# Value projection of two heads at once in float32r, and an early first normalisation

### What does this kernel compute?

```python
q = rmsnorm(x @ wq.T + bq, gq).reshape(B, L, 16, 128)
k = rmsnorm(x @ wk.T + bk, gk).reshape(B, L, 16, 128)
v = (x @ wv.T + bv).reshape(B, L, 16, 128)
# 16 sequence shifts of k and v, 5 channel rolls of q mixed by w_mix
k_sh, v_sh = k[:, idx], v[:, idx]
scores = einsum('cblhd,bslhd->blhsc', q_all, k_sh) * scale
attn = softmax(einsum('blhsc,c->blhs', scores, w_mix[0]))
out = einsum('blhs,bslhd->blhd', attn, v_sh).reshape(B, L, 2048) @ wo.T + bo
x = x + ga * out
h = layernorm(x) * (1 + cb) + sb          # then the feed-forward:
gu = h @ ternary(w_gate_up).T
y = rmsnorm(silu(gate) * up) @ ternary(w_proj).T
```

### Which lines change?

Heads go in pairs (8 iterations of 8 units; a pair runs batch by batch, head by head). Each unit projects values of both heads for one half of the next batch, in three float32r passes. Weights of the odd head have landing and staging tiles of their own, values lie in what was `hTf`, which this loop no longer reads, and VectorE makes the keys after its copy of the probabilities. The last unit takes the statistics of batch 0, GpSimd and ScalarE normalise it before the barrier, and the last block starts with its transposes; the last two lots of ternary weights are transposed behind its first projection.

```diff
-        def project_v(h, b, u):
-            reach(pe, s_wv, h + 1)
-            reach(pe, s_v0, u)
-            for t in range(T):
-                c = slice(b * S + t * P, b * S + (t + 1) * P)
+        def project_v(p, b, half, k):
+            reach(pe, s_wv, 2 * (p + 1))
+            reach(pe, s_v0, k)
+            for i in range(2):
+                c = slice(b * S + (2 * half + i) * P, b * S + (2 * half + i + 1) * P)
                 for kt in range(KT):
-                    mm = pe.matmul(ps[:, bpv, t * P:(t + 1) * P], hTf[:, kt, c], wvb[:, kt * P:(kt + 1) * P],
-                                   start=kt == 0, stop=kt == KT - 1)
+                    mm = three_pass(pe, ps[:, bpv, 2 * i * P:2 * (i + 1) * P], (hTh[:, kt, c], hTl[:, kt, c]),
+                                    (wvh[:, kt, :], wvl[:, kt, :]), kt == 0, kt == KT - 1)
             mm.then_inc(s_pv, 1)
...
+        project(0, 0, 0, 0, bpq, 0, s_pq, s_q)
+        mix(0, 1)
+        project(0, 0, 0, 0, bpk, 1, s_pk, s_k)
+        project_v(0, 0, 0, 0)
+        project_v(0, 0, 1, 1)
+        reach(pe, s_mixed, 2)
+        over(nc.tensor, N, lambda p: [step(p, b, r) for b, r in order])
...
     @block.scalar
...
+            if b < B - 1 or more:
+                v_raw(u + 2)
+            if j > 5 and more:
+                stage(p + 1, j - 6)
             reach(act, s_outp, 2 * u)
             reach(act, s_attn, u + 1)
             act.copy(yh[:], ps[:, bat, :]).then_inc(s_y, 1)
-            if b == B - 2 and not is_last(h, N):
-                stage_v(h + 1)
-                stage(h + 1)
+            if j == 5 and more:
+                stage_v(p + 1)
...
+        act.wait_ge(s_nm, 1)
+        for t in range(T):
+            act.activation(acc[:, t, :], x[:, t, :], ACT.Identity, bias=nm[:, t:t + 1], scale=rl[:, t:t + 1]).then_inc(s_xn, 1)
+        act.activation(warm[:], cn[:, CO:CO + 1], ACT.Sigmoid)
...
     @block.vector
...
-            if not last:
-                q_out(h if b < B - 1 else h + 1, (b + 1) % B, u + 1)
-                k_out((b + 1) % B, u + 1)
+            if j < 7 or more:
+                q_out(p if j < 7 else p + 1, 1 - r, u + 1)
             reach(dve, s_attn, u)
             reach(dve, s_tr, 2 * u + 2)
             dve.tensor_copy(pT[:, T:2 * T, :].rearrange("p j n -> p (j n)"), ps[:, bs + 1, :]).then_inc(s_pTd, 1)
-
+            if j < 7 or more:
+                k_out((b + r) % B, 1 - r, u + 1)
+            else:
+                statistics_first()
...
     @block.gpsimd
...
+        def stage_v(p):
+            for r in range(2):
+                c = slice(r * P, (r + 1) * P)
+                reach(pool, s_wvh, 4 * p + r + 1)
+                pool.tensor_tensor(wvl[:, :, c], land[r][:, 2 * D:3 * D].rearrange("p (k n) -> p k n", k=KT),
+                                   wvh[:, :, c].bitcast(F32), ALU.subtract).then_inc(s_wv, 1)
...
 def ffn1(nc, g, ctx, block):
...
+        to_features(0)
         pe.wait_ge(s_id, 1)
-        ternary(0, 1, 2, 3, 4, 5)
-        to_features(0)
+        ternary(0, 1, 2, 3)
         pe.wait_ge(s_ca, 2)
         pe.wait_ge(s_cd, 2)
         for n in range(len(units) + 2):
             if n < len(units):
                 project(n)
-            if n == 1:
+            if n == 0:
+                ternary(4, 5)
+            if n == 3:
                 pe.wait_ge(s_ca, 4)
```

More of the change, by code:

```diff
@@ L1600, in shifted_attention @@
     hTf, hTh, hTl, acc, rbk, rr = g["hTf"], g["hTh"], g["hTl"], g["acc"], g["rb"], g["rrms"]
-    land, oland, cols, tland = g["first1"]
+    land_even, oland, cols, tland = g["first1"]
+    land = (land_even, g["land_odd"])
     roll, mixed_first = g["roll"], g["gate_w_then_mixed"]
[L1604 to L1607, removed]
+    rolls = mixed_first[:, 1, 0:P]
+    wqm = (mixed_first[:, 0, :], sb("wq_mixed_odd", [P, D])[:])
+    bqk = (mixed_first[:, 1, P:P + 2], sb("bq_bk_odd", [P, 2])[:])
+    bqm = (mixed_first[:, 1, P + 2:P + 3], sb("bq_mixed_odd", [P, 1])[:])
+    even = [w[:].rearrange("p k n -> p (k n)") for w in g["gate_w"]]
+    sb("w_lead", [P, 16])
+    wh, wl = ((even[i], sb("w_odd_" + n, [P, 2 * D], F32R)[:]) for i, n in enumerate(("hi", "lo")))
+    wh, wl = tuple(wh), tuple(wl)
+    wvh = sb("wv_hi", [P, KT, 2 * P], F32R)
+    wvl = sb("wv_lo", [P, KT, 2 * P], F32R)
+    bv = sb("bv", [P, 2 * P])
     mark = sb("mark", [P, T])
-    woh = sb("wo_hi", [P, D], F32R)
-    wol = sb("wo_lo", [P, D], F32R)
+    woh = sb("wo_hi", [P, 2, D], F32R)
+    wol = sb("wo_lo", [P, 2, D], F32R)
     qT = sb("qT", [P, S])
     kx = sb("kT_wrapped", [P, P + S + NEXT])
-    v0 = sb("v_raw", [P, T, P])
-    v = sb("v", [P, 2, T, P])
-    vh = sb("v_from_half", [P, 2, T, P])
+    v0 = sb("v_raw", [P, 2, 2 * P])
+    v, vh = (hTf[:, k, :].rearrange("p (n t d) -> p n t d", n=2, t=T) for k in range(2))
     Sm = sb("masked_scores", [P, T, KEYS])
@@ L1644, in shifted_attention @@
              "t_landed t_bf16_done t_parts_done t_summed t_scaled t_compared t_step sq_zeroed x_biased x_gained x_done").split()])
-    N = H1
+    st, mv, vl, ng, rl, nm = g["norm3"]
+    s_st, s_mv, s_vl, s_ng, s_rl, s_nm, s_xn = g["s_norm3"]
+    warm = sb("sigmoid_table", [P, 1])
+    N = H1 // 2
     x, BR = g["x"], g["BR"]
-    MIX = 2
+    order = [(b, r) for b in range(B) for r in range(2)]
     def score_tile(t):
@@ L1656, in _ @@
     def _(sp):
[L1657 to L1669, removed]
@@ L1671, in step @@
-        def step(h, last=False):
-            from_half(1, 4 * h + 1)
-            if not last:
-                reach(sp, s_wo, h + 1)
[L1675 to L1690, removed]
+        def by_pair(n):
+            w = a[n]
+            return w.rearrange("(p r) n -> p r n", r=2) if len(w.shape) == 2 else w.rearrange("(p r) m n -> p r m n", r=2)
+        def weights(p):
+            for r in range(2):
+                h = 2 * p + r
+                reach(sp, s_w, 2 * (h - 1))
+                sp.dma_start(land[r][:, 0:3 * D], by_pair("w1")[p, r]).then_inc(s_wl, 16)
+                sp.dma_start(land[r][:, 3 * D:], by_pair("rows1")[p, r].partition_broadcast(P)).then_inc(s_wl, 16)
@@ new lines, in from_half @@
+        def from_half(b, half, k):
+            reach(sp, s_v, k + 1)
+            n, s_vh, t = b % 2, (s_vh0, s_vh1)[b % 2], slice(2 * half, 2 * half + 2)
+            sp.dma_start(vh[0:HALF, n, t], v[HALF:P, n, t]).then_inc(s_vh, 16)
+            if half:
+                sp.dma_start(vh[HALF:P, n, 1:T - 1], v[0:HALF, n, 2:T]).then_inc(s_vh, 16)
+                sp.dma_start(vh[HALF:P, n, T - 1], v[0:HALF, n, 0]).then_inc(s_vh, 16)
+            else:
+                sp.dma_start(vh[HALF:P, n, 0], v[0:HALF, n, 1]).then_inc(s_vh, 16)
@@ new lines, in step @@
+        def step(p, b, r):
+            j = 2 * b + r
+            q = 2 * p + j // 4
+            if j == 0 and not is_last(p, N):
+                weights(p + 1)
+            if j < 2 and not (is_last(p, N) and r):
+                h = 2 * p + r
+                reach(sp, s_wo, h + 1)
+                sp.dma_start(oland[:], by_pair("wo1")[p + r, 1 - r]).then_inc(s_ol, 16)
+            if j % 4 == 2 and not (is_last(p, N) and j > 4):
+                reach(sp, s_tw, q + 1)
+                i = j // 4
+                sp.dma_start(tland[:].rearrange("p g n -> p (g n)"), by_pair("w_ffn1")[p + i, 1 - i]).then_inc(s_tl, 16)
+            if not (is_last(p, N) and b == B - 1):
+                from_half((b + 1) % B, r, 8 * p + j + 2)
@@ L1692, in _ @@
+        from_half(0, 0, 0)
+        from_half(0, 1, 1)
+        over(nc.sync, N, lambda p: [step(p, b, r) for b, r in order])
     @block.tensor
@@ L1696, in h_batch, with mix, project @@
             return hTh[:, kt, c], hTl[:, kt, c]
-        def mix(h):
+        def mix(p, r):
+            h = 2 * p + r
             reach(pe, s_rolls, h + 1)
             for kt in range(KT):
-                pe.matmul(ps[:, bat, kt * P:(kt + 1) * P], land[:, kt * P:(kt + 1) * P], rolls,
+                pe.matmul(ps[:, bat, kt * P:(kt + 1) * P], land[r][:, kt * P:(kt + 1) * P], rolls,
                           start=True, stop=True)
             pe.matmul(ps[:, bat, D:D + 1], rolls, head_col(1, h), start=True, stop=True).then_inc(s_mix, 1)
-        def project(h, b, u, bank, part, done, free):
-            reach(pe, s_w, 2 * h + 1 + part)
+        def project(p, b, r, u, bank, part, done, free):
+            reach(pe, s_w, 2 * (2 * p + r) + 1 + part)
             reach(pe, free, u)
@@ L1756, in transpose_probs, with attend @@
                     mm.then_inc(s_tr, 1)
-        def attend(b, u):
-            reach(pe, s_v, u + 1)
-            reach(pe, (s_vh0, s_vh1)[b % 2], 24 * (u - b % 2) + 48)
+        def attend(p, b, r, u):
+            reach(pe, s_v, u - r + 2)
+            reach(pe, (s_vh0, s_vh1)[b % 2], 40 * (4 * p + b - b % 2) + 80)
             reach(pe, s_yl, u)
@@ L1769, in attend @@
                     slice(0, T, T - 1), slice(0, 2 * T, 2 * T - 1))
```

(228 more changed lines are left out.)

75 lines of the change are left out of this document (41 added, 34 removed).

### What does the profiler show before the change?

How to read it: one execution, slowest core, us unless ns; L and a number is a source line. 1 busy time by engine, 2 the same in 40 slices (tenths; PEclk the granted TensorE clock), 3 DMA queues, 4 the chain that set the end, 5 groups by cost and what they waited for, 6 DMA issues and landing times. The chain is left out here.

```text
span 1750.2 us, 38372 instructions
## 1 busy us (share of the span) xinstructions
PE 1641.5 (94%) x13186; PEld 1420.8 (81%) x13186; DVE 1118.7 (64%) x2922; ACT 751.9 (43%) x1623; POOL 737.4 (42%) x703
## 2 busy tenths in 40 slices
PE   5799999999999999977589999999999999998897
PEld 2599999999999999963468888888888888887786
DVE  4466556666656665575746666666666666666776
ACT  3343443433433434443424444444444444443664
POOL 2255555555555555653433322222222222226365
PEclk8699999999999999998799999999999999999799
DMA  4200000000000000020001111111111111110001
GB/s 161 114 21 21 20 20 20 20 20 20 20 20 20 20 20 20 4 68 1 21 13 45 45 43 43 43 43 45 45 44 45 44 44 43 43 31 19 1 13 37
DMA packets 41828, 60.21 MB, mean 34 GB/s; under 512 B 6024, under 2 KB 32428, under 8 KB 41520
## 3 DMA queue, kind: packets, MB, share of 16 engines
q1 hardware_dynamic: 41776, 59.54, 11.7%
HBM read 40.64 MB, written 2.10 MB: 24 GB/s over the span
## 5 line engine op out<-in xcount | busy, mean ns | idle before, releaser
L1982 POOL TENSOR_TENSOR c_v<-c_v_raw,c_wv_and_bv 128x512 f32<-128x512 f32 x64 | 81.2, 1268 | 481.1 <-ACT c_v_raw L1823 481.1
L1841 ACT ACTIVATE c_probs<-c_masked_scores,c_minus_max_scaled,rrms 128x256 f32<-128x256 f32 x256 | 151.0, 591 | 98.2 <-DVE c_minus_max_scaled L1943 98.1
L1929 DVE TENSOR_TENSOR c_attnT_lo<-c_ps,c_attnT_hi 128x512 fp32r<-128x512 f32 x64 | 44.3, 692 | 192.2 <-ACT c_attnT_hi L1857 192.2
L103 PE MATMUL a_ps<-a_w_hi,hTh 128*128 128x256 f32 x512 | 150.1, 293 | 8.1 <-POOL a_w_lo L720 8.1
L105 PE MATMUL a_ps<-a_w_hi,hTl 128*128 128x256 f32 x512 | 143.3, 280 | 0.0
L104 PE MATMUL a_ps<-a_w_lo,hTh 128*128 128x256 f32 x512 | 143.3, 280 | 0.0
L645 DVE TENSOR_TENSOR a_k<-a_ps,a_sig_kv 128x512 f32<-128x512 f32 x64 | 44.2, 691 | 149.4 <-ACT a_sig_kv L599 149.4
L599 ACT ACTIVATE a_sig_kv<-a_ps 128x512 f32<-128x512 f32 x128 | 76.6, 598 | 132.6 <-PE a_ps L105 132.6
L1720 PE MATMUL c_ps<-c_wv_and_bv,hTf 128*128 128x128 f32 x1024 | 125.1, 275 | 0.0
L1732 PE MATMUL c_ps<-c_kT_wrapped,c_qT 128*64 128x256 f32 x1024 | 124.6, 385 | 0.0
L1720 PEld LDWEIGHTS c_ps<-c_wv_and_bv,hTf 128*128 128x128 f32 x1024 | 119.9, 192 | 0.2
(11 more groups left out here) (357 smaller groups left out, 5054.0 us busy)
## 6 DMA issues: line engine op xcount, KB each, us to landing
w_landing<-in_w SPq DMA_DIRECT2D x16, 512.0 KB, 3.2
c_v_from_half<-c_v SPq DMA_DIRECT2D x64, 128.0 KB, 2.2
then_keys_norm_and_first<-in_w SPq DMA_DIRECT2D x16, 384.0 KB, 3.0
c_v_from_half<-c_v SPq DMA_DIRECT2D x64, 96.0 KB, 2.2
then_keys_norm_and_first<-in_wqk SPq DMA_DIRECT2D x2, 2056.0 KB, 9.9
BR<-in_wmod SPq DMA_DIRECT2D x2, 1536.0 KB, 9.8
then_keys_norm_and_first<-in_w_ffn SPq DMA_DIRECT2D x16, 192.0 KB, 2.5
wo_landing<-in_wo SPq DMA_DIRECT2D x16, 128.5 KB, 2.1
```

What stands on the lines that cost most here:

```text
L103: pe.matmul(out, lh, rh, start=start, stop=False)
L1841: act.activation(pr[:, t, :], Sm[:, t, :], ACT.Exp, bias=nmq[:, t:t + 1], scale=rr[:, 2, b * T + t:b * T + t + 1], accum_out=den[:, b % 2, ...
L1982: pool.tensor_tensor(v[:, b % 2], v0[:], bcast(wvb[:, D:D + P], 1, T), ALU.add).then_inc(s_v, 1)
```

### What were the times without the change?

| | |
|---|---|
| median of 3 runs | 1748.2 us (1746.73 to 1748.38) |
| profiled execution | 1751.97 us, span 1750.2 us |
| busy, share of the span | PE 94%, PE weight loads 81%, DVE 64%, ACT 43%, POOL 42% |
| mean granted TensorE clock | 0.966 of full speed |
| first and last matmul of the scores (L1732) start | 920.6 and 1605.3 us |

### Faster or slower?

The edit saved 1.8% of the run time.

The changed kernel takes 1717.64 us (median of 4 runs, 1716.0 to 1718.47) against 1748.29 us (4 runs beside it): 30.65 us less, a ratio of 0.9822 with a 95% interval of 0.981 to 0.9834.

The account below looks back on a forecast made before the run. TensorE was taken to set the pace in the second attention loop. 25 + 2.7 - 1.2 = 26.5 us off 1748.2 gave 1721.7, taken as 1721 us, range 1714 to 1730; faster 0.95, the same 0.02, slower 0.03.

Parts of the forecast that it names:

- The main cause: Second attention loop, TensorE: a unit's value projection falls from 1.79 us to about 1.48 us, saving 0.31 to 0.42 us.
- 25 us for 64 units: Second attention loop: the shorter value projection saves 0.39 us in each of 64 units.
- 1.2 us at its start: Ahead of the loop: two value projections on one bank with an eviction between, a mix and more staging lose this.
- 0.38 us, as forecast: Saving per unit of the second attention loop from the shorter value projection: forecast 0.31 to 0.42 us, taken as 0.39.
- Slack: Second attention loop: the other engines keep their slack, so the shorter matmul group shows in the time directly.
- The feared wait: Attention output's low part, 0.3 us early before: new 0.6 us wait in 64 units loses 38 us, 1760 us; slower 0.03.
- The keys: VectorE makes them after the probability copy in the attention loop; slack of about a microsecond was seen.
- a wait in only some units: Second attention loop: milder form of the feared wait, costing a few microseconds.
- the edges: Around the last block's start: moving statistics and normalisation into the last attention unit gains 2.7 us net.
- a gap between loop and last block that is 4.5 us shorter: Start of the last block: statistics and normalisation moved into the last attention unit save 4.5 us.
- 1.8 us for transposes moved behind the first projection: Last block: a third of the 5.3 us of ternary transposes moves behind the first projection, reducing the gain.

### Why was the prediction nearly right, and the term that it missed?

**The main cause, as predicted.** The kernel got faster because the value projection of the second attention became shorter on the engine that sets the pace: twelve float32r matmuls of 256 columns in place of sixteen float32 records of 128. A plain unit (one head, one batch, no mix of query weights) went from 10.66 to 10.28 us. With that projection alone put back to plain float32, the changed kernel took 1740.95 us, a ratio of 0.9951 against 0.9822 to the kernel before, 22.6 of the 30.65 us. The Trainium skill says in "FP8 and Floating Point Precision", section "TensorE Precision Notes", that true float32 takes four passes through the array; the rows fit it, with 0.223 us for a float32 matmul of 128 columns (two records of 0.112) and 0.114 us for one float32r matmul of 256, 3.9 times as much per column. They do not prove it: a float32r matmul of 128 columns, with half the columns, took 0.113 us too.

**The size.** The loop was put at 25 us for 64 units, less 1.2 us at its start, 23.8 together. The traces have 24.0 (26.7 gained from the first to the last scores, 2.7 more ahead of them, most of it a mix and a value group that moved there). That it fits so closely is partly luck. A plain unit gave 0.38 us, as forecast. The start lost nothing beyond the moved pieces: its one new wait, 0.77 us for the single bank of values, was made up by the first value group, which took about 1.4 us and not 2.2. Units with a mix gained 0.5 to 0.6 us, 0.1 to 0.2 more than plain ones, by a cause that no run here tried, and the last unit but one got a new wait of 1.57 us.

**Slack, mostly as predicted.** The feared wait for the low part of the attention output did not come: it is ready 0.4 us before TensorE uses it, as it was 0.3 us before. The keys were ready at 1505.80, 1.2 us before the scores at 1506.98. The new wait of 1.57 us in one unit is of the kind that was allowed for, a wait in only some units.

**The step that failed: the edges.** They were summed as a gap between loop and last block that is 4.5 us shorter, less 1.8 us for transposes moved behind the first projection, 2.7 us, all of it put down to the early normalisation. Two things were wrong. First, the last block's slots, which say behind which of its units the next batches are prepared, were left out of the sum. Before, TensorE waited 2.5 us there for the low parts of batch 1 and then ran at half the granted clock; with the new slots, which make these parts one unit earlier and half of the next batch's normalisation three units later, wait and low clock are gone. With the old slots put back alone both returned, that block took 4.15 us longer in the trace, and the time was 1722.37 us. The Trainium skill says in "TensorE: Matmul & The Clock Gate", section "What's actually happening", that the clock is low by default and activity releases it. The rows agree: 0.50 granted behind the wait, 1.00 in the same place without it.

Second, the early normalisation was given too much. With it back in the last block the time was 1719.13 us, no different by the intervals, and the traces give it 1.7 us where 2.7 were forecast. It shortened the gap by 2.43 us and not 4.5: with it ScalarE, which normalises and loads its sigmoid table, ended last ahead of the barrier, 0.9 us after VectorE, and the first projection still waited 1.90 us for VectorE's copies of the ternary weights.

The gap shrank by 5.3 us in all, so 2.8 of that came without the early normalisation. The likely reason is that GpSimd's gain and residual of batch 2, which ended at 1618.38 just ahead of the old barrier, are now spread over the last two units and end at 1583.76, nearly 11 us ahead of the block. Without the early normalisation the block started 1.9 us sooner after the last unit's scores than before, and its ternary transposes took 4.37 us and not 5.30, with more of them at the full clock; together that is the 2.8 us. This is read from the traces and was not tried alone.

Together the edges gave 9.9 us in the profiled executions, not 2.7: 2.8 from the gap without the early normalisation, 1.7 from the early normalisation, and 5.4 in the rest of the last block, where the stall was. The profiled execution of the kernel before was 3.7 us above its median, so the time came out only 3.4 us below the 1721 us that was predicted. The range of 1714 to 1730 held it, but not by its own terms: it had no term for the slots or for GpSimd's end.

### What carries over to other kernels?

On an engine without gaps, try three-pass float32r against float32 at the width that you have. Here, with 256 columns it saved 22.6 us of the kernel's time; with 128 columns the kernel took 1798.73 us, 58 us more than with float32. So find something (here a second head) to fill the columns. Where a diff also moves small slots of side work, look in the trace for a wait at that place and for the granted clock behind it: 2.5 us of waiting cost over 4 us. Before giving a gap to the work that is moved out of it, see which engine ends last ahead of the barrier.

### What was not expected of the hardware?

A float32r matmul of 128 columns took as long as one of 256, 0.113 us from start to start. The Trainium skill states in "TensorE: Matmul & The Clock Gate", section "LDWEIGHTS (loading the stationary operand)", that loading weights takes about their columns over 1.2 in nanoseconds, by which I estimate 107 ns for 128. The measured 0.113 us would fit that each matmul waits for its weights, but no run here told it apart from a limit of the matmul itself.

Tiny operations of VectorE took several times as long while GpSimd ran long products. In the last pair, where GpSimd multiplies `acc`, and in an earlier pair, where it does not, on the timeline of the changed kernel:

```profile
1492.32 0.17 DVE L1959 TENSOR_SCALAR c_t_scales<-c_t_scales 128x6 bf16<-128x6 bf16 x1
```
```profile
1573.89 2.81 POOL L2093 TENSOR_TENSOR acc<-acc,BR 128x256 f32<-128x256 f32 x4 [2.22 <-DVE acc L1946]
1574.70 0.65 DVE L1959 TENSOR_SCALAR c_t_scales<-c_t_scales 128x6 bf16<-128x6 bf16 x1
...
1578.49 1.60 PE L1792 MATMUL c_ps<-c_probsT,hTf 128*128 128x128 f32 x12 [1.57 <-DVE c_probsT L2013]
```

Six elements per partition took 0.65 us and not 0.17, close to the 0.70 us of each of GpSimd's four products. VectorE's chain with these operations in it took 3.3 us and not 1.7, and TensorE waited 1.57 us in that unit for the copy of the probabilities behind it. The Trainium skill says in "SBUF — State Buffer", section "Who interferes with whom", that such operations can contend with GpSimd for a shared pair of ports; the rows agree, though no run here took GpSimd's products away.
